# Another order of SyncE's transfers and of the low parts on POOL, in a WKV and FFN kernel

## The chip, the cores and the metric

One core of a Trainium2 chip runs the whole kernel. The metric is the device time of one execution in microseconds (us); smaller is better. The engines are PE (matmuls, with the weight loads of PE shown as PEld), DVE (vector), ACT (scalar), POOL (GpSimd) and SP (SyncE), which here only issues DMAs. Each engine works through its own instructions in order and waits on semaphores for the others.

## The reference

`x` and `ctx` are 64 batches of 256 tokens by 1024 channels, in float32. The reference does two residual blocks:

```python
x = x + wkv(w, u, k=layernorm(x), v=ctx)      # a recurrence over the tokens, per channel
x = x + ffn(layernorm(x))
# wkv: y_t = (sum of the decayed past exp(k) v, plus exp(u + k_t) v_t) / (the same without v)
# ffn: h @ W.T + a mixture of LoRA experts:
#      probs = softmax(h @ gate_w.T); the top 2 of 8, their weights summing to 1, times 16
#      + sum over the experts of weight * (h @ A_e.T) @ B_e.T
```

## The kernel before

**Tiles and stages.** A batch is two tiles of 128 tokens (j = 0, 1). A step `s` works on several batches at once: the wkv of batch s, the loads of s + 1 and s + 2, the second norm of batch s - 1, the FFN of batch s - 2. Each step has four quarters, q = 0 to 3. In the wkv a quarter is one pair of channel blocks (256 channels, with channels on partitions and tokens along the free axis); in the FFN two quarters make one tile, one for each half of the 1024 outputs (`out_ps[0]`, `out_ps[1]`). PE, ACT, POOL and DVE run the middle of the steps in a hardware loop of ten steps per turn; SP's steps are all written out. `s.ago(n)` is the batch of n steps ago, and `.real` says that it exists.

**The wkv of a pair.** DVE turns a pair of keys (`e_quad` to `e_t`) and of values (`ctx_sb` to `v_t`, L712). POOL's `keys` makes the key products (L372 `ek`, L380 `ekv`, for even pairs also L384 `num`). DVE sums over the tokens (L736) and adds the present (L746). ACT makes the reciprocal of `den` (L497, L499). POOL's `quotient` multiplies (for even pairs L396 first, then L400, which writes `y_t`).

**From the wkv to the FFN.** PE's `turn_y` transposes `y_t` back to tokens (L577): in quarter 0 tile 0 of the batch before, in quarter 1 tile 1, each in two halves; the first half takes pairs 0 and 1, the second pairs 2 and 3. DVE adds it to `x` (L761). ACT's `second_norm` makes `xn` and its fp16 part `x_half` (L491); POOL's `rest_x` (L406) makes the low part, the rest that fp16 leaves. SP's `turn_x` (L317) issues two transposing DMAs per tile, one for the fp16 part as soon as ACT is done, one for the low part as soon as POOL is done; both land in `x_parts`.

**The FFN.** PE's `project` (L585 to L587) makes gate and LoRA inputs and is the first that reads a tile of `x_parts`. `main` (L601 to L603) makes the outputs, three fp16 products each; `lora` (L608 to L610) adds the experts and ends each output half. DVE's `evacuate` (L753) adds a half to `x`. SP's `store` (L291) writes a tile out when both halves are in.

**What sets the order around the change.** All orders are written out by hand, in the function `step` of each engine; the only planner is the reader. In quarter 1 DVE's order is: turn the keys of pair 2, evacuate the first half of tile 0, turn the values of pair 2. In quarter 3 DVE turns the first keys of the next batch before it evacuates the first half of tile 1. SP issues all DMAs but the instruction fetches on one queue, so an issue stands behind all that were issued before it, and behind any wait that SP is in. `move_e` is 16 issues, `load_ctx` 4, `turn_x` 2, the others 1.

Of the kernel before, what the change touches and what calls it, by code (L numbers as in the profile page):

```python
# [89 lines left out]
def wait(eng, sem, value):  # L90

    if not isinstance(value, int) or value > 0:
        eng.wait_ge(sem, value)


def wkv_ffn(nc, x, ctx_in, w, u, W, gate_w, A, B, out):
# [29 lines left out]
    with ExitStack() as stack:  # L126
# [145 lines left out]
        @block.sync  # L272
        def _(sp):
            for m, row in enumerate((w, u)):
                sp.dma_start(wu_row[:, m, :].rearrange("k (a i) -> k a i", i=Q),
                             row.rearrange("(a k i) -> k a i", a=QUADS, i=Q)).then_inc(S["small_loaded"], 16)
            for j in range(J):
                sp.dma_start(xb[:, 0, j, :], x_v[0, j]).then_inc(x_loaded[0][j], 16)
            W_v = W.rearrange("(t p) h -> p t h", p=P)
            row = 0  # L280
            for n, stage in enumerate(w_stages):
                sp.dma_start(stage, W_v[:, row:row + stage.shape[1]]).then_inc(w_loaded[n], 16)
                row += stage.shape[1]
            sp.dma_start(a_stage, A.rearrange("e r h -> (e r) h")).then_inc(S["lora_loaded"], 16)
            sp.dma_start(gate_stage[0:NE], gate_w).then_inc(S["lora_loaded"], 16)
            sp.dma_start(b_rows[:, :, :],
                         B.rearrange("e (p t) r -> p e (t r)", t=CH)).then_inc(S["lora_loaded"], 16)

            def store(b, j):
                wait(sp, S["out_ready"], b.count(4, 2 * j + 2))  # L290
                sp.dma_start(out_v[b.index, j], xb[:, b.slot(SLOTS), j, :]).then_inc(stored[j], 16)  # L291

            def load_x(b, j):
                if b.loop is None:
                    wait(sp, S["exp_ready"], b.ago(2).count(2, j + 1))
                wait(sp, stored[j], b.ago(SLOTS).count(16, 16))
                sp.dma_start(xb[:, b.slot(SLOTS), j, :], x_v[b.index, j]).then_inc(x_loaded[b.slot(2)][j], 16)

            def load_ctx(b):
                for a in range(QUADS):  # L300
                    sp.dma_start(ctx_sb[a * Q:a * Q + Q, b.slot(2)], ctx_v[b.index, a]).then_inc(ctx_loaded[b.slot(2)], 16)  # L301

            def move_e(b):

                wait(sp, S["exp_ready"], b.count(2, 2))
                for a in range(QUADS):
                    for g in range(QUADS):
                        sp.dma_start(e_quad[a * Q:a * Q + Q, b.slot(2)].rearrange("i (j g) c -> i j g c", j=J)[:, :, g],  # L308
                                     e_nat[g * Q:g * Q + Q].rearrange("i j (a c) -> i j a c", a=QUADS)[:, :, a]
                                     ).then_inc(e_moved[b.slot(2)], 16)  # L310

            def turn_x(b, j):

                wait(sp, S["out_summed"], b.ago(1).count(4, 2 * j + 2))
                for part, ready in enumerate(("half_ready", "rest_ready")):
                    wait(sp, S[ready], b.count(2, j + 1))
                    sp.dma_start_transpose(x_parts[:, part, j], x_half[:, j, part]).then_inc(x_moved[j], 16)  # L317

            def step(s):
                if s.ago(3).real:  # L320
                    store(s.ago(3), 1)
                if s.loop is None and s.number == 1:
                    sp.wait_ge(S["set_split"], SETUP)
                if s.ago(-2).real:
                    load_x(s.ago(-2), 0)
                if s.ago(-1).real:
                    wait(sp, S["v_turned"], s.count(PAIRS, 0))
                    load_ctx(s.ago(-1))
                if s.ago(2).real:
                    turn_x(s.ago(2), 1)  # L330
                if s.ago(-2).real:
                    load_x(s.ago(-2), 1)
                if s.ago(-1).real:
                    move_e(s.ago(-1))
                if s.ago(1).real:
                    turn_x(s.ago(1), 0)
                if s.ago(2).real:
                    store(s.ago(2), 0)


            load_ctx(Batch(None, 0, NB))
            load_x(Batch(None, 1, NB), 0)
            move_e(Batch(None, 0, NB))
            load_x(Batch(None, 1, NB), 1)

            for n in range(0, NB + 3):
                step(Batch(None, n, NB))
            sp.wait_ge(stored[0], 16 * NB)
            sp.wait_ge(stored[1], 16 * NB)

        @block.gpsimd
        def _(pool):
# [12 lines left out]
            def keys(b, q):  # L365

                n, i = b.count(PAIRS, q + 1), q % 2
                if b.loop is None and b.number == 0 and q == 0:
                    pool.wait_ge(S["tables"], 3)
                wait(pool, S["e_turned"], n)  # L370
                wait(pool, S["den_ready"], b.count(2 * PAIRS, 2 * (q - 1)))
                nc.gpsimd.tensor_tensor(ek[:, i], e_t[:, i], grow[:, 2 * q:2 * q + 2, :], ALU.mult).then_inc(S["ek_ready"], 1)  # L372
                wait(pool, S["ek_ready"], n)
                wait(pool, S["v_turned"], n)
                wait(pool, S["y_turned"], b.ago(1).count(4, 0))
                if i:
                    wait(pool, S["num_ready"], b.count(PAIRS, q - 1))
                else:
                    wait(pool, S["p_ready"], b.count(2 * PAIRS, 2 * (q - 1)))
                nc.gpsimd.tensor_tensor(ekv[:, i], ek[:, i], v_t[:, i], ALU.mult).then_inc(S["ekv_ready"], 1)  # L380
                nc.gpsimd.tensor_copy(y_t[:, b.slot(2), 2 * q:2 * q + 2, 0:1], v_t[:, i, :, 0:1]).then_inc(S["y_first"], 1)
                if not i:
                    wait(pool, S["ekv_ready"], n)
                    nc.gpsimd.tensor_tensor(num[:, 0, :, 1:T], ekv[:, 0, :, 1:T],  # L384
                                            rho[:, 2 * q:2 * q + 2].unsqueeze(2).to_broadcast([P, 2, T - 1]),
                                            ALU.mult).then_inc(S["share_ready"], 1)

            def quotient(b, q):

                if q % 2:  # L390
                    wait(pool, S["num_ready"], b.count(PAIRS, q + 1))
                else:
                    half = b.count(PAIRS // 2, q // 2 + 1)
                    wait(pool, S["share_ready"], half)
                    wait(pool, S["p_ready"], b.count(2 * PAIRS, 2 * (q + 1)))
                    nc.gpsimd.tensor_tensor(num[:, 0, :, 1:T], num[:, 0, :, 1:T], past_sb[:, :, 1:T],  # L396
                                            ALU.add).then_inc(S["num_added"], 1)
                    wait(pool, S["num_added"], half)
                wait(pool, S["r_ready"], b.count(PAIRS, q + 1))
                nc.gpsimd.tensor_tensor(y_t[:, b.slot(2), 2 * q:2 * q + 2, 1:T], num[:, q % 2, :, 1:T], den[:, q % 2, :, 1:T],  # L400
                                        ALU.mult).then_inc(S["y_ready"], 1)

            def rest_x(b, j):

                wait(pool, S["half_ready"], b.count(2, j + 1))
                nc.gpsimd.tensor_tensor(x_half[:, j, 1, :], xn[:, j, :], x_half[:, j, 0, :], ALU.subtract).then_inc(S["rest_ready"], 1)  # L406

            def step(s):
                for q in range(PAIRS):
                    last = (s, q - 1) if q else (s.ago(1), PAIRS - 1)  # L410
                    if last[0].real:
                        quotient(*last)
                    if q == 0 and s.ago(2).real:
                        rest_x(s.ago(2), 1)
                    if q == 2 and s.ago(1).real:
                        rest_x(s.ago(1), 0)
                    coming = (s, q + 1) if q < PAIRS - 1 else (s.ago(-1), 0)
                    if coming[0].real:
                        keys(*coming)

            steps(pool, step)

        @block.scalar
# [464 lines left out]
```

## Time and profile before

| what | value |
|---|---|
| median of 3 runs | 1937.36 us (1936.59 to 1939.32) |
| the profiled execution | 1932.35 us |
| its span, first to last instruction | 1930.5 us |
| PE busy | 1828.7 us, 95% |
| DVE busy | 1755.7 us, 91% |
| ACT busy | 1625.0 us, 84% |
| POOL busy | 1554.3 us, 81% |
| granted clock of PE, mean over the span | 0.985 |

The busy shares are averages over the span; what a step waits for is read from the waits of an engine and from the instructions in order of time. A matmul's end is modelled, since matmuls are pipelined: PE's beat is read from the starts. In a row of the timeline a bracket such as `[0.31 <-DVE v_t L712]` says how long the engine was idle before that instruction, and what ended the wait; `issue` there means that nothing that the profile shows was waited for.

### The profile page before, as it was taken

What the parts mean: (1) busy time and instruction counts of PE and PEld (TensorE: products, weight loads), DVE (VectorE), ACT (ScalarE), POOL (GpSimd) and SP (SyncE); (2) the same over time, 40 slices, a digit from 0 to 9 for tenths busy, and PEclk for the clock granted to TensorE, in tenths of its full rate; (3) what the DMA queues carried; (4) which work ended last, traced back from release to release, by engine and by line L of the source; (5) the groups of instructions that cost most, each with busy time, mean ns of one, the idle gap of its engine ahead of it and who ended that gap; (6) DMA issues with size and microseconds to landing.
All of it is one profiled execution on the core that took longest, in us unless ns stands there. A gap on an engine that the chain in (4) does not pass through costs nothing.

```text
span 1930.5 us, 39003 instructions
## 1 busy us (share of the span) xinstructions
PE 1828.7 (95%) x11226; PEld 1009.2 (52%) x11226; DVE 1755.7 (91%) x4152; ACT 1625.0 (84%) x3353; POOL 1554.3 (81%) x1417
## 2 busy tenths in 40 slices
PE   3199999999999999999999999999999999999999
PEld 2155555555555555555555555555555555555554
DVE  6899999999999999999989999989999999999982
ACT  5788888889888889889888888888988888988852
POOL 1688888878888888888878888878888888888870
PEclk9599999999999999999999999999999999999999
DMA  9377887787777788678778778778778878877742
GB/s 240 93 168 184 177 198 181 182 186 186 178 189 187 181 182 189 180 186 198 182 171 201 181 173 198 185 173 193 185 176 192 193 175 185 200 180 184 173 96 66
DMA packets 461351, 343.79 MB, mean 178 GB/s; under 512 B 295080, under 2 KB 427176, under 8 KB 461104
## 3 DMA queue, kind: packets, MB, share of 16 engines
q1 hardware_dynamic: 461104, 340.96, 74.2%
q8 instruction: 98, 1.61, 0.3%
q14 instruction: 149, 1.22, 0.2%
HBM read 139.50 MB, written 67.11 MB: 107 GB/s over the span
## 4 chain that ended last, share of the span: by engine, by line
PE 47%; SPq 18%; DVE 17%; DMA 10%; issue 6%; POOL 2%; ACT 1%; DVEq 0%; POOLq 0%
PE out_ps L601 11%; PE out_ps L602 11%; PE out_ps L603 11%; DMA x_parts<-x_half 9%; SPq L317 7%; SPq L308 6%; SPq L301 3%; PE yx_ps L577 3%; DVE v_t L712 3%; DVE q_ps L736 2%; DVE xb L753 2%; DVE den L746 2%; PE hl_ps L585 2%; DVE p_ps L736 2%; POOL ek L372 2%
## 5 line engine op out<-in xcount | busy, mean ns | idle before, releaser
L601 PE MATMUL out_ps<-w_hi,x_parts 128*128 128x512 f16 x2048 | 777.6, 380 | 0.0
L602 PE MATMUL out_ps<-w_lo,x_parts 128*128 128x512 f16 x2048 | 777.6, 380 | 0.0
L603 PE MATMUL out_ps<-w_hi,x_parts 128*128 128x512 f16 x2048 | 777.4, 380 | 0.0
L372 POOL TENSOR_TENSOR ek<-e_t,grow 128x512 f32<-128x512 f32 x256 | 326.6, 1276 | 215.1 <-DVE e_t L712 215.1
L736 DVE TENSOR_TENSOR_SCAN q_ps<-own_ps,ek 128x255 f32<-128x255 f32 x512 | 327.2, 682 | 73.5 <-POOL ek L372 67.8
L380 POOL TENSOR_TENSOR ekv<-ek,v_t 128x512 f32<-128x512 f32 x256 | 325.9, 1273 | 52.4 <-DVE v_t L712 33.3
L400 POOL TENSOR_TENSOR y_t<-num,den 128x510 f32<-128x510 f32 x256 | 325.3, 1271 | 31.8 <-ACT den L499 12.8
L603 PEld LDWEIGHTS out_ps<-w_hi,x_parts 128*128 128x128 f16 x2048 | 200.2, 98 | 242.2 <-issue 0.6
L601 PEld LDWEIGHTS out_ps<-w_hi,x_parts 128*128 128x128 f16 x2048 | 200.4, 98 | 191.8 <-issue 0.6
L602 PEld LDWEIGHTS out_ps<-w_lo,x_parts 128*128 128x128 f16 x2048 | 200.3, 98 | 186.4 <-issue 0.5
L406 POOL TENSOR_TENSOR x_half<-xn,x_half 128x1024 f16<-128x1024 f32 x128 | 273.4, 2136 | 18.2 <-ACT x_half L491 18.2
L746 DVE SCALAR_TENSOR_TENSOR den<-ek,rho,q_ps 128x255 f32<-128x255 f32 x512 | 222.9, 477 | 5.0
L753 DVE SCALAR_TENSOR_TENSOR xb<-out_ps,sc,xb 128x512 f32<-128x512 f32 x256 | 184.8, 723 | 43.2 <-PE out_ps L610 32.3
L585 PE MATMUL hl_ps<-ag,x_parts 128*128 128x136 f16 x1024 | 189.0, 224 | 35.6 <-DMA x_parts<-x_half 28.7
L586 PE MATMUL hl_ps<-ag,x_parts 128*128 128x136 f16 x1024 | 188.7, 224 | 0.0
L587 PE MATMUL hl_ps<-ag,x_parts 128*128 128x136 f16 x1024 | 188.7, 224 | 0.0
L712 DVE STREAM_TRANSPOSE e_t<-e_quad 128x512 f32<-128x512 f32 x256 | 180.4, 705 | 0.0
L577 PE MATMUL yx_ps<-ident,y_t 128*128 128x128 f32 x1024 | 155.5, 275 | 25.3 <-POOL y_t L400 25.0
L712 DVE STREAM_TRANSPOSE v_t<-ctx_sb 128x512 f32<-128x512 f32 x256 | 179.3, 700 | 0.0
L761 DVE SCALAR_TENSOR_TENSOR xb<-yx_ps,xb 128x512 f32<-128x512 f32 x256 | 166.2, 684 | 4.2 <-PE yx_ps L577 4.2
L497 ACT ACTIVATE den<-den 128x510 f32<-128x510 f32 x256 | 158.0, 617 | 14.1 <-DVE den L746 7.6
L577 PEld LDWEIGHTS yx_ps<-ident,y_t 128*128 128x128 f32 x1024 | 128.9, 142 | 75.3 <-POOL y_t L400 25.8
(120 smaller groups left out, 3372.4 us busy)
## 6 DMA issues: line engine op xcount, KB each, us to landing
xb<-in_x_dram SPq DMA_DIRECT2D x128, 512.0 KB, 5.0
ctx_sb<-in_ctx_dram SPq DMA_DIRECT2D x256, 256.0 KB, 6.8
e_quad<-e_nat SPq DMA_DIRECT2D x1024, 64.0 KB, 2.0
out_dram<-xb SPq DMA_DIRECT2D x128, 512.0 KB, 3.0
x_parts<-x_half SPq DMA_TRANSPOSE x256, 3.9
xb<-in_L_ffn_W_dram SPq DMA_DIRECT2D x1, 2048.0 KB, 9.5
xn<-in_L_ffn_W_dram SPq DMA_DIRECT2D x1, 1024.0 KB, 11.7
x_parts<-in_L_ffn_W_dram SPq DMA_DIRECT2D x1, 1024.0 KB, 13.7
```

Source lines behind the costliest of these rows:

```text
L372: nc.gpsimd.tensor_tensor(ek[:, i], e_t[:, i], grow[:, 2 * q:2 * q + 2, :], ALU.mult).then_inc(S["ek_ready"], 1)
L380: nc.gpsimd.tensor_tensor(ekv[:, i], ek[:, i], v_t[:, i], ALU.mult).then_inc(S["ekv_ready"], 1)
L400: nc.gpsimd.tensor_tensor(y_t[:, b.slot(2), 2 * q:2 * q + 2, 1:T], num[:, q % 2, :, 1:T], den[:, q % 2, :, 1:T], ALU.mult).then_inc(S["y_r ...
L406: nc.gpsimd.tensor_tensor(x_half[:, j, 1, :], xn[:, j, :], x_half[:, j, 0, :], ALU.subtract).then_inc(S["rest_ready"], 1)
L577: mm = nc.tensor.transpose(to, y_t[:, b.slot(2), HC * h + c, j * P:j * P + P], ident[:, :])
L585: nc.tensor.matmul(hl_ps[:, 0:AG], x_hi[:, j, k, :], ag_hi[:, k, :], start=(k == 0), stop=False)
L601: nc.tensor.matmul(out_ps[o][:, :], x_hi[:, j, k, :], w_hi[:, k, at], start=(k == 0), stop=False)
L602: nc.tensor.matmul(out_ps[o][:, :], x_hi[:, j, k, :], w_lo[:, k, at], start=False, stop=False)
L603: nc.tensor.matmul(out_ps[o][:, :], x_lo[:, j, k, :], w_hi[:, k, at], start=False, stop=False)
L712: nc.vector.transpose(dst[:, q % 2].rearrange("p c (g i) -> p c g i", i=Q), src[:, b.slot(2), :, 2 * q * Q:2 * q * Q + 2 * Q].rearrange("p ...
L736: nc.vector.tensor_tensor_scan(out=dst[:, c, 1:T], data0=decay_ps[:, 2 * q + c:2 * q + c + 1].to_broadcast([P, T - 1]), data1=src[:, q % 2 ...
L746: nc.vector.scalar_tensor_tensor(dst[:, q % 2, c, 1:T], src[:, q % 2, c, 1:T], rho[:, 2 * q + c:2 * q + c + 1], past[:, c, 1:T], ALU.mult, ...
```

## The change

Two orders are changed, and nothing is added or taken away.

On SP, the two transposing transfers of tile 1 (`turn_x(s.ago(2), 1)`) move from behind the load of tile 0 and the four context loads to ahead of them, right behind the store that opens the step. The 16 moves of `e_nat` (`move_e`) move ahead of the load of tile 1, so that this load now stands between them and the transposing transfers of tile 0.

On POOL, the low part of tile 0 (`rest_x(s.ago(1), 0)`) stays in quarter 2 and moves ahead of the quotient of pair 1. The low part of tile 1 moves from quarter 0 of the next step, where it stood behind the quotient of pair 3, to the end of quarter 3, behind the first keys of the next batch and so ahead of that quotient. It is for the same batch as before: `s.ago(2)` in the next step is `s.ago(1)` in this one.

```diff
@@ SP, step
                 if s.loop is None and s.number == 1:
                     sp.wait_ge(S["set_split"], SETUP)
+                if s.ago(2).real:
+                    turn_x(s.ago(2), 1)
                 if s.ago(-2).real:
                     load_x(s.ago(-2), 0)
                 if s.ago(-1).real:
                     wait(sp, S["v_turned"], s.count(PAIRS, 0))
                     load_ctx(s.ago(-1))
-                if s.ago(2).real:
-                    turn_x(s.ago(2), 1)
+                if s.ago(-1).real:
+                    move_e(s.ago(-1))
                 if s.ago(-2).real:
                     load_x(s.ago(-2), 1)
-                if s.ago(-1).real:
-                    move_e(s.ago(-1))
                 if s.ago(1).real:
                     turn_x(s.ago(1), 0)
@@ POOL, step
                 for q in range(PAIRS):
+                    if q == 2 and s.ago(1).real:
+                        rest_x(s.ago(1), 0)
                     last = (s, q - 1) if q else (s.ago(1), PAIRS - 1)
                     if last[0].real:
                         quotient(*last)
-                    if q == 0 and s.ago(2).real:
-                        rest_x(s.ago(2), 1)
-                    if q == 2 and s.ago(1).real:
-                        rest_x(s.ago(1), 0)
                     coming = (s, q + 1) if q < PAIRS - 1 else (s.ago(-1), 0)
                     if coming[0].real:
                         keys(*coming)
+                    if q == 3 and s.ago(1).real:
+                        rest_x(s.ago(1), 1)
```

## Rows read from the trace of the kernel before

**Rows 1.** Waits of PE, 100 to 1860 us: total, times, longest.
```profile
PE hl_ps L585 <- DMA x_parts<-x_half: 14.5, 25, 1.4
PE hl_ps L585 <- issue: 6.6, 4, 1.9
```

**Rows 2.** Timeline of PE: start us, length us, engine, line, operation.
```profile
106.80 0.27 PE L577 MATMUL yx_ps<-ident,y_t 128*128 128x128 f32 x1
...
900.95 0.23 PE L585 MATMUL hl_ps<-ag,x_parts 128*128 128x136 f16 x1
...
906.70 0.60 PE L577 MATMUL yx_ps<-ident,y_t 128*128 128x128 f32 x4
...
914.81 0.38 PE L609 MATMUL out_ps<-b_lo,hw_hi 128*128 128x512 f16 x1
915.02 0.38 PE L610 MATMUL out_ps<-b_hi,hw_lo 128*128 128x512 f16 x1
...
916.25 0.23 PE L585 MATMUL hl_ps<-ag,x_parts 128*128 128x136 f16 x1 [0.19 <-DMA x_parts<-x_half]
...
1849.59 0.27 PE L577 MATMUL yx_ps<-ident,y_t 128*128 128x128 f32 x1
```

**Rows 3.** Timeline of POOL, one step from 904 to 934 us.
```profile
904.46 1.27 POOL L400 TENSOR_TENSOR y_t<-num,den 128x510 f32<-128x510 f32 x1
905.69 2.15 POOL L406 TENSOR_TENSOR x_half<-xn,x_half 128x1024 f16<-128x1024 f32 x1
907.78 1.29 POOL L372 TENSOR_TENSOR ek<-e_t,grow 128x512 f32<-128x512 f32 x1
...
916.95 1.27 POOL L380 TENSOR_TENSOR ekv<-ek,v_t 128x512 f32<-128x512 f32 x1 [0.31 <-DVE v_t L712]
...
922.60 1.29 POOL L372 TENSOR_TENSOR ek<-e_t,grow 128x512 f32<-128x512 f32 x1
...
928.95 1.28 POOL L372 TENSOR_TENSOR ek<-e_t,grow 128x512 f32<-128x512 f32 x1 [1.00 <-DVE e_t L712]
930.50 1.28 POOL L380 TENSOR_TENSOR ekv<-ek,v_t 128x512 f32<-128x512 f32 x1 [0.27 <-DVE v_t L712]
...
932.85 1.28 POOL L400 TENSOR_TENSOR y_t<-num,den 128x510 f32<-128x510 f32 x1
```

**Rows 4.** Timeline of DVE in the same step.
```profile
915.44 0.75 DVE L753 SCALAR_TENSOR_TENSOR xb<-out_ps,sc,xb 128x512 f32<-128x512 f32 x1 [0.16 <-PE out_ps L610]
...
923.92 1.28 DVE L736 TENSOR_TENSOR_SCAN q_ps<-own_ps,ek 128x255 f32<-128x255 f32 x2 [1.12 <-POOL ek L372]
...
928.16 0.71 DVE L712 STREAM_TRANSPOSE e_t<-e_quad 128x512 f32<-128x512 f32 x1
```

**Rows 5.** Timeline of PE and POOL in another step.
```profile
1366.83 0.27 PE L577 MATMUL yx_ps<-ident,y_t 128*128 128x128 f32 x1
...
1392.77 1.28 POOL L400 TENSOR_TENSOR y_t<-num,den 128x510 f32<-128x510 f32 x1
```

**Rows 6.** Timeline where PE's transposition waited for a late quotient.
```profile
706.64 1.27 POOL L400 TENSOR_TENSOR y_t<-num,den 128x510 f32<-128x510 f32 x1 [2.12 <-issue]
...
708.04 0.20 PEld L577 LDWEIGHTS yx_ps<-ident,y_t 128*128 128x128 f32 x2 [0.33 <-issue]
```

**Rows 7.** POOL's waits; one window, busy us by engine, then PE's granted clock.
```profile
POOL y_t L400 <- issue: 9.3, 4, 2.5
...
987.00:989.07 2.07, 0.14 (x1) 0.00 (x1) 0.90 (x2) 1.00 (x1) 1.04 (x1) 1.00 0.05 12
```

**Rows 8.** Timeline of SP's issues in one step (x: how many issues).
```profile
902.58 0.34 SPq L291 DMA_DIRECT2D out_dram<-xb  x1
...
905.91 6.94 SPq L317 DMA_TRANSPOSE x_parts<-x_half  x2
...
924.42 2.63 SPq L317 DMA_TRANSPOSE x_parts<-x_half  x2
```

**Rows 9.** Timeline of POOL before the first full step.
```profile
104.64 1.27 POOL L400 TENSOR_TENSOR y_t<-num,den 128x510 f32<-128x510 f32 x1
```

## Prediction

> **What bounds the kernel now.** I read five views in this order. First the shares of busy time in the table: two engines are busy over nine tenths of the span, PE and DVE, so for everything that is moved I have to ask which of them waits for it. Second, PE's waits from 100 to 1860 us, the steady part: there are only two groups, both in front of `project` (L585), 25 waits for `x_parts` with 14.5 us together and 4 waits with 6.6 us at the back edge of the hardware loop [rows 1]. Everything else on PE goes back to back. Third, PE's own beat. As its mark I take the second `turn_y` of the first quarter (L577: tile 0, pairs 2 and 3 of the batch before), and call its start T. T is at 106.80 for batch 1 and at 1849.59 for batch 62 [rows 2]: 61 intervals in 1742.79 us, 28.57 us each. PE's waits explain little of that. The view draws a matmul 0.38 us long where the next one starts 0.21 us later [rows 2], so each wait may be 0.17 us longer than it is drawn: 21.1 + 29 x 0.17 = 26.0 us, 0.43 a step. PE alone would beat at 28.57 - 0.43 = 28.14 us.
>
> Fourth, POOL around T. The last `quotient` of a batch (pair 3, L400) starts at 904.46 and is 1.27 us long, so it ends at 905.73 [rows 3]; PE turns that pair at 906.70 [rows 2]. That is 0.97 us of slack. Right behind this quotient stands the low part of tile 1 (L406): 905.69 to the next key at 907.78, 2.09 us of POOL's time [rows 3]. Fifth, SP: a store, loads and context, then two transposing transfers that take 6.94 us to issue, then a load and the 16 moves of `e_nat` up to 924.42, and there the other two transposing transfers in only 2.63 us [rows 8].
>
> **The change, part by part.**
>
> *SP's part.* It moves `turn_x` of tile 1 ahead of `load_x` and `load_ctx`, and `move_e` ahead of the second `load_x`; the same 28 issues of a step stand in another order. Today the transfers of tile 1 are issued 3.3 us behind the store of 902.58, behind 1.5 MB of loads, and take 3.5 us each where those behind the moves take 1.3 [rows 8]: they wait for the queue. Ahead of the loads I price them at 1.3, as soon as the low part exists, so they land some us before PE wants them. All that this can give is PE's waits for `x_parts`: 14.5 + 25 x 0.17 = 18.8 us [rows 1]. The loads that come later cost nothing by who reads them: the context of the next batch is first turned by DVE in the last quarter, the `x` tiles are for two batches ahead. `move_e` stays behind the context in both orders.
>
> *POOL's part, tile 0.* Its low part goes in front of the quotient of pair 1 instead of behind it. Both stand between the products of pair 2 and the key of pair 3, so that key starts when it did; cost nothing.
>
> *POOL's part, tile 1.* Its low part goes from behind the quotient of pair 3 to ahead of it. POOL's sum is the same, and the next key stays where it was. But pair 3 is done 2.09 us later, at 905.73 + 2.09 = 907.82, where PE wanted it at 906.70. So PE waits. Whether once or in every step depends on whether DVE and POOL may run ahead of PE. They may not: there is a closed ring through the three engines. I add it up on the step that begins at T = 906.70:
> - PE, in order, from T to the last matmul of the first output half (L610 at 915.02): 8.32 us [rows 2].
> - DVE waits for just that one: the first `evacuate` of tile 0 begins at 915.44, released by PE: 0.42 [rows 4].
> - Behind it in DVE's order stands `turn_values` of pair 2, and POOL's product of pair 2 (L380) waits for that, 916.95, released by DVE's `v_t`: 1.51 [rows 3].
> - POOL, in order, up to the key of pair 3 (L372 at 922.60): 5.65, with pair 1's quotient and tile 0's low part in it [rows 3].
> - DVE's scan of pair 3 at 923.92: 1.32; then DVE, in order, up to the turn of the next batch's first key, 928.16: 4.24 [rows 4].
> - POOL's key at 928.95: 0.79; its product at 930.50: 1.55; the quotient of pair 3 at 932.85: 2.35; its end 1.28 later, 934.13 [rows 3].
>
> From T to the end of pair 3 that is 27.43 us. 0.27 of it is a wait of POOL for `v_t` [rows 3]; another step shows 1366.83 to 1394.05, 27.22 us [rows 5], and I take this one. From the end of a late quotient to PE's transposition go 0.13 us, 707.91 to 708.04 [rows 6]. So the ring has 27.35 us now, stays under PE's 28.14 and does not show. The change puts the 2.09 us of the low part into it: **29.44 us**, over PE's 28.14. From then on the ring sets the beat, PE waits some 29.44 - 28.14 = 1.3 us at `turn_y` in each step, and what SP's part saves (0.3 us a step) is swallowed by that wait.
>
> *Back edges.* Four times POOL loses time right in front of that quotient, 9.3 us in all, released by issue [rows 7]. The gap lies in the ring and I take it whole; if it passes under the low part it is 0. PE's 6.6 us there [rows 1] pass beside it. PE's clock I leave as it is: in 2.07 us around a back edge in which PE worked 0.14 us the granted clock is 1.00, the 2.4 GHz level [rows 7], and the new waits are shorter.
>
> *Start and end.* Before the first T the quotient of pair 3 starts at 104.64 [rows 9]; with the low part first it ends 2.09 + 1.27 later, at 108.00, and T comes at 108.13 instead of 106.80: +1.3. After batch 62 no keys of a next batch stand ahead of the low part, so the last steps go at PE's beat as before: 0.
>
> *The sum.* 61 x 29.44 = 1795.8, with 9.3 for the back edges 1805.1, against 1742.8 now: +62.3; with the start +63.6. On the profiled execution's 1932.35 us this gives 1996. That execution was 5.0 us below the median of the runs shown (1937.36); on the median the sum is 2001.0, and since a median is asked I take that.
>
> *Its bounds.* Below: the back edges hide under the low part (-9.3) and the runs lie as low as the profiled execution (-5.0): 1987. Above: PE's 6.6 us of back edges come on top, and each wait costs one matmul's 0.21 more [rows 2], since a weight load that has waited too is no longer ahead of its matmul, 61 x 0.21 = 12.8: 2020.
>
> **The rivals.**
>
> *The low part is covered (faster).* If POOL stood far enough ahead of PE, only the gain of SP's part would be left: 1937.4 - 18.8 = 1919. It decides at a slack of 2.09 + 0.13 = 2.2 us before T. For it: POOL idles elsewhere in the step, 1.00 us before the key of 928.95 [rows 3]. Against it: that idle time ends with DVE's turn, a link of the ring; the slack is 0.97; and each link is a semaphore or an engine's order. Chance 0.06.
>
> *The other tile's transfers come late (slower still).* Tile 0's two transposing transfers now stand straight behind a load of 512 KB. If they then cost 6.94 us instead of 2.63: SP issues the second transfer of tile 1 from T - 1.35 (the low part's end) to T, needs at most 2.99 for load and context (902.92 to 905.91) and 11.57 for the moves and a load (912.85 to 924.42) [rows 8], and is at T + 14.6; 6.94 later at 21.5; and PE started 3.4 after the last such issue (912.85, 916.25) [rows 2, 8], so 24.9. PE on its own beat wants `project` 5.75 before its next T (900.95 to 906.70) [rows 2], at 28.14 - 5.75 = 22.4, and has 1.3 to spare: 1.2 us a step, 73 in all, 2074. At the short price they are there at 20.6. What stands ahead is a third of the bytes, and a third of the extra 4.31 still makes 22.0, in time. Chance 0.05. The Trainium skill, DMA: Bandwidth & Descriptors, section Queues, rings and completion order, says that each DMA engine takes its descriptors in ring order. By that rule these transfers do wait for the load's bytes, as the 6.94 against 2.63 agrees with; the full extra would give this rival's 2074.
>
> *It cancels (within 0.2%).* If only 1.2 of the 2.09 us reached the ring, it would beat at today's 28.57: 1937. Nothing in the rows cuts that instruction in two. Chance 0.02.
>
> **How the numbers follow.** Forecast 0.87, rivals 0.06, 0.05 and 0.02. A measurement of this kernel can tell about 0.2% from no change. Faster 0.06, same 0.02, slower 0.92. The bounds of the forecast, 1987 to 2020, hold most of its 0.87; I set the range a little wider, 1984 to 2024, for links of the ring that vary by a few hundredths of a us.
>
> **What would show it.** In the changed kernel PE waits at L577 for POOL's `y_t` in nearly every step, about 1.1 us each as drawn, 60 to 75 us in sum, and hardly at L585 for `x_parts`; T to T is 29.4 us; POOL has the low part of tile 1 directly ahead of the quotient of pair 3; DVE's waits for PE's L610 and POOL's for `v_t` grow by about 1 us a step; tile 1's transfers are issued in 1.3 us each, the second after a wait for POOL's low part. I am wrong in the ring if T to T stays near 28.2, and wrong in the queue if PE still waits at L585 by more than now.

## The result, and the profile after

The changed kernel takes 1998.63 us in the median (1996.57 to 2000.44), the kernel before, run beside it, 1936.97 us (1935.88 to 1939.32). The ratio is 1.0316, with a 95% interval from 1.0298 to 1.0334: slower by 61.7 us on the medians, where 63.6 were predicted.

| what | after |
|---|---|
| the profiled execution | 2000.44 us |
| its span, first to last instruction | 1998.6 us |
| PE busy | 1844.6 us, 92% |
| DVE busy | 1761.2 us, 88% |
| ACT busy | 1624.6 us, 81% |
| POOL busy | 1554.8 us, 78% |
| granted clock of PE, mean over the span | 0.981 |

The engines do the same work: POOL's busy time moved by 0.5 us, DVE's by 5.5, and PE's by 15.9 as drawn. The busy shares fell because the span grew. Where PE's new idle time sits is told by its waits from 100 to 1860 us (total, times, longest), the view of [rows 1]:

```profile
PE yx_ps L577 <- POOL y_t L400: 64.2, 56, 3.2
PE hl_ps L585 <- issue: 8.5, 4, 2.3
```

The 25 waits for `x_parts` of [rows 1] are gone, and a group that was not there stands in their place: PE waits for POOL's quotient in nearly every step. Only the 4 waits at the back edges are left of the old ones, 1.9 us longer in sum.

The next fence follows one step around the ring, in the timelines of PE, DVE and POOL; its rows answer to those of [rows 2 to 4]:

```profile
941.10 0.66 PE L577 MATMUL yx_ps<-ident,y_t 128*128 128x128 f32 x4 [1.11 <-POOL y_t L400]
...
949.90 0.75 DVE L753 SCALAR_TENSOR_TENSOR xb<-out_ps,sc,xb 128x512 f32<-128x512 f32 x1 [0.62 <-PE out_ps L610]
...
951.40 1.27 POOL L380 TENSOR_TENSOR ekv<-ek,v_t 128x512 f32<-128x512 f32 x1 [0.77 <-DVE v_t L712]
...
957.07 1.28 POOL L372 TENSOR_TENSOR ek<-e_t,grow 128x512 f32<-128x512 f32 x1
...
958.38 1.28 DVE L736 TENSOR_TENSOR_SCAN q_ps<-own_ps,ek 128x255 f32<-128x255 f32 x2 [1.12 <-POOL ek L372]
...
962.62 0.71 DVE L712 STREAM_TRANSPOSE e_t<-e_quad 128x512 f32<-128x512 f32 x1
...
963.41 1.28 POOL L372 TENSOR_TENSOR ek<-e_t,grow 128x512 f32<-128x512 f32 x1 [0.99 <-DVE e_t L712]
964.76 1.28 POOL L380 TENSOR_TENSOR ekv<-ek,v_t 128x512 f32<-128x512 f32 x1
...
967.12 2.14 POOL L406 TENSOR_TENSOR x_half<-xn,x_half 128x1024 f16<-128x1024 f32 x1
969.22 1.27 POOL L400 TENSOR_TENSOR y_t<-num,den 128x510 f32<-128x510 f32 x1
...
970.54 0.66 PE L577 MATMUL yx_ps<-ident,y_t 128*128 128x128 f32 x4 [1.11 <-POOL y_t L400]
```

From start to start the links are 8.80 (PE, with the hand-over to DVE), 1.50, 5.67, 1.31, 4.24, 0.79, 1.35, 2.36, 2.10 (the low part) and 1.32 us (the quotient and the hand-over to PE): 29.44 in all, and 970.54 - 941.10 is 29.44. The low part of tile 1 now stands between the last product's work and the quotient that PE waits for. POOL ends that quotient at 970.49 and PE starts 0.05 later. In [rows 3] the same quotient was 0.97 us early.

The whole run, by T and by what interrupts it, in the timeline of PE:

```profile
108.11 1.11 PE L577 MATMUL yx_ps<-ident,y_t 128*128 128x128 f32 x4 [3.18 <-POOL y_t L400]
...
999.99 0.66 PE L577 MATMUL yx_ps<-ident,y_t 128*128 128x128 f32 x4 [1.11 <-POOL y_t L400]
...
1024.54 0.23 PE L585 MATMUL hl_ps<-ag,x_parts 128*128 128x136 f16 x1 [1.96 <-issue]
...
1031.96 0.60 PE L577 MATMUL yx_ps<-ident,y_t 128*128 128x128 f32 x4
...
1917.63 0.66 PE L577 MATMUL yx_ps<-ident,y_t 128*128 128x128 f32 x4 [1.08 <-POOL y_t L400]
```

T goes from 108.11 to 1917.63, 1809.52 us for the 61 intervals, where the prediction had 1805.1. Of them 56 lie between 29.38 and 29.45. The first is 32.51. The four with a back edge are 32.22, 32.35, 31.97 (999.99 to 1031.96) and 32.03. Two of these places, and the stretch behind one, in the view of windows (busy us of PE, PEld, DVE, ACT and POOL with counts, then PE's granted clock, the DMA share, GB/s):

```profile
107.40:114.23 6.83, 6.12 (x17) 2.83 (x18) 4.72 (x11) 1.74 (x3) 4.51 (x5) 0.50 0.87 205
...
1025.60:1029.01 3.41, 3.41 (x16) 1.76 (x14) 3.24 (x10) 2.76 (x7) 3.06 (x3) 0.50 0.73 200
1029.01:1032.00 2.99, 2.99 (x18) 1.65 (x17) 2.95 (x8) 2.83 (x8) 2.40 (x3) 1.00 1.44 135
```

At these pauses of PE the granted clock falls to 0.50, the 1.2 GHz level, and then returns to 1.00: from 107.4 us, within the wait of 3.18 us that ends at the first T, and behind each of the four back edges. In the kernel before, the clock is at 1.00 from 115 to 1920 us.

The waits of the other two engines in the ring, 100 to 1860 us:

```profile
POOL y_t L400 <- ACT den L499: 75.2, 59, 4.1
POOL ekv L380 <- DVE v_t L712: 47.3, 62, 0.9
...
POOL y_t L400 <- issue: 2.0, 4, 0.7
...
DVE xb L761 <- PE yx_ps L577: 40.4, 65, 1.1
DVE xb L753 <- PE out_ps L610: 36.6, 59, 0.6
```

The same rows of the kernel before, but for POOL's waits by `issue`, which were 9.3 us [rows 7]; DVE's wait at L761 had no row in that stretch:

```profile
POOL ekv L380 <- DVE v_t L712: 32.7, 73, 1.5
...
POOL y_t L400 <- ACT den L499: 6.7, 16, 0.7
...
DVE xb L753 <- PE out_ps L610: 18.9, 41, 1.3
```

POOL's wait for `den` has grown most. It stands at the quotient of pair 0, some 5 us behind T (at 946.09 in the step above), and is not in the ring: POOL waits once more, 2.00 us for DVE, before the key of pair 2. SP, one step (the rows answer to [rows 8]):

```profile
936.56 4.52 SPq L317 DMA_TRANSPOSE x_parts<-x_half  x2
...
943.71 11.11 SPq L308 DMA_DIRECT2D e_quad<-e_nat  x16
954.92 0.52 SPq L297 DMA_DIRECT2D xb<-in_x_dram  x1
955.55 3.01 SPq L317 DMA_TRANSPOSE x_parts<-x_half  x2
```

Tile 1's two transfers take 4.52 us, with a wait for POOL's low part inside: the second is issued from 939.84, when that part is done, and takes 1.23. Tile 0's take 3.01 behind the load, 2.63 in [rows 8].

### The profile page after: what moved, and what is told of

The parts are those of the page before. It is cut to its first block, busy times and chain, and to the rows that moved or that the text cites. A ratio compares the mean times of both kernels' runs of the same rounds, so it can differ in the third digit from the quotient of the medians.

```text
span 1998.6 us, 38998 instructions
## 1 busy us (share of the span) xinstructions
PE 1844.6 (92%) x11226; PEld 1012.1 (51%) x11226; DVE 1761.2 (88%) x4152; ACT 1624.6 (81%) x3353; POOL 1554.8 (78%) x1417
## 4 chain that ended last, share of the span: by engine, by line
DVE 44%; PE 35%; issue 14%; POOL 5%; DMA 1%; DVEq 0%; ACT 0%; SPq 0%; POOLq 0%
PE out_ps L601 9%; PE out_ps L602 9%; PE out_ps L603 9%; DVE v_t L712 8%; DVE q_ps L736 7%; DVE den L746 6%; PE yx_ps L577 5%; DVE e_t L712 5%; DVE xb L753 5%; DVE past_sb L736 4%; POOL ek L372 4%; DVE p_ps L736 4%; DVE num L746 2%; DVE w_second L808 1%; PE out_ps L610 1%
## 5 line engine op out<-in xcount | busy, mean ns | idle before, releaser
L577 PE MATMUL yx_ps<-ident,y_t 128*128 128x128 f32 x1024 | 159.1, 279 | 91.6 <-POOL y_t L400 91.4
L761 DVE SCALAR_TENSOR_TENSOR xb<-yx_ps,xb 128x512 f32<-128x512 f32 x256 | 175.6, 686 | 49.4 <-PE yx_ps L577 46.4
L577 PEld LDWEIGHTS yx_ps<-ident,y_t 128*128 128x128 f32 x1024 | 124.6, 142 | 158.8 <-POOL y_t L400 119.1
```

The costliest lines, as they stand in the source:

```text
L577: mm = nc.tensor.transpose(to, y_t[:, b.slot(2), HC * h + c, j * P:j * P + P], ident[:, :])
```

## The experiments

All ratios are to the kernel before, run beside them.

**The two parts apart.** The first kernel, e1, has POOL's part alone, with SP's order of the kernel before; the second, e2, SP's part alone, with POOL's order of the kernel before. e1 against the changed kernel:

```diff
-                if s.ago(2).real:
-                    turn_x(s.ago(2), 1)
                 if s.ago(-2).real:
                     load_x(s.ago(-2), 0)
...
                     load_ctx(s.ago(-1))
+                if s.ago(2).real:
+                    turn_x(s.ago(2), 1)
+                if s.ago(-2).real:
+                    load_x(s.ago(-2), 1)
                 if s.ago(-1).real:
                     move_e(s.ago(-1))
-                if s.ago(-2).real:
-                    load_x(s.ago(-2), 1)
```

> Only POOL's part of the change; SP's order is that of before. The ring theory (tile 1's low part stands in a ring of PE, DVE and POOL) expects the whole loss here: T to T 29.4 us, about 1999 us (1990 to 2006), PE waiting for POOL's quotient in nearly every step, and the waits of PE for x_parts gone although SP's order is the old one, since PE comes 1.3 us later to each project. The rival (the new order of SP's queue costs the time, by transfers that come late) expects no loss: about 1937 us.

Measured: 1998.9 us (1995.01 to 2002.85), ratio 1.0314 (1.0289 to 1.0339); the median of T to T is 29.42. PE's waits, 112 to 1840 us:

```profile
PE yx_ps L577 <- POOL y_t L400: 58.5, 54, 1.2
...
PE hl_ps L585 <- issue: 8.5, 4, 2.6
...
PE hl_ps L585 <- DMA x_parts<-x_half: 1.4, 3, 0.9
```

The whole loss is POOL's part. With SP in its old order PE's waits for `x_parts` all but vanish too, since PE comes later: in the full change SP's part had nothing left to save.

e2 against the changed kernel:

```diff
-                    if q == 2 and s.ago(1).real:
-                        rest_x(s.ago(1), 0)
                     last = (s, q - 1) if q else (s.ago(1), PAIRS - 1)
                     if last[0].real:
                         quotient(*last)
+                    if q == 0 and s.ago(2).real:
+                        rest_x(s.ago(2), 1)
+                    if q == 2 and s.ago(1).real:
+                        rest_x(s.ago(1), 0)
...
-                    if q == 3 and s.ago(1).real:
-                        rest_x(s.ago(1), 1)
```

> Only SP's part of the change; POOL's order is that of before. The ring theory expects no wait of PE for the quotient and the waits for x_parts gone: 18.8 us off 1937, about 1918 us (1912 to 1926), T to T 28.1 us but for the back edges of the loop. The rival (SP's queue) expects the loss of the full change here: about 1999 us. If tile 0's transfers behind the load of 512 KB are late, PE still waits at project and it ends at 1937 or above.

Measured: 1932.18 us (1929.19 to 1935.08), ratio 0.9971 (0.9960 to 0.9983): a gain of some 6 us, a third of the 18.8; the expected 1918 was missed. PE's waits, 112 to 1840 us:

```profile
PE hl_ps L585 <- issue: 12.1, 4, 3.5
PE hl_ps L585 <- DMA x_parts<-x_half: 5.2, 13, 1.3
```

and a window behind the second back edge, columns as above:

```profile
700.70:704.11 3.41, 2.82 (x25) 2.83 (x26) 1.35 (x2) 1.26 (x2) 1.71 (x3) 0.50 0.43 161
```

Two things ate the rest. 5.2 us of waits for `x_parts` stay, in 13 steps, and all 13 are in front of tile 0's `project`. Of the 25 waits of [rows 1], 15 with 9.7 us were tile 1's and 10 with 4.8 us tile 0's: the new order takes away tile 1's alone. And the back edges grew: PE's waits there are 12.1 us where they were 6.6 [rows 1], the clock is low behind each, and the four intervals take 131.3 us together (32.67, 33.15, 32.43 and 33.07) where they took 124.6 (31.32, 30.45, 31.53 and 31.29). That is 6.7 us lost in four steps, and the other 57 steps save as much: from T(1) to T(62) the two traces are even, 1742.81 us against 1742.79. The 6 us show in the medians, since the profiled execution of before, 1932.35 us, is the fastest of that kernel on record.

**Which of POOL's two moves.** e3 is the changed kernel with the low part of tile 1 behind the quotient again; tile 0's stays ahead of its quotient.

```diff
                     if last[0].real:
                         quotient(*last)
+                    if q == 0 and s.ago(2).real:
+                        rest_x(s.ago(2), 1)
...
-                    if q == 3 and s.ago(1).real:
-                        rest_x(s.ago(1), 1)
```

> The full change with one step undone: tile 1's low part stands behind the quotient of pair 3 again; tile 0's stays ahead of the quotient of pair 1, SP's order is the new one. The ring theory expects the same as with SP's part alone, about 1918 us (1912 to 1926), because tile 0's low part stays between the same two instructions of POOL. A rival in which tile 0's low part delays the key of pair 3 expects more than that, by up to 61 x 1.2 = 73 us.

Measured: 1932.06 us (1929.1 to 1933.89), ratio 0.9964 (0.9948 to 0.9981), the same as SP's part alone (the expected 1918 was missed here too). So moving tile 0's low part costs nothing that shows, and the one moved step of tile 1 makes the whole loss.

**Half of the step.** In e4, against the changed kernel, the low parts are made in two instructions of 512 columns each. For tile 1 the first half stands ahead of the quotient, the second behind it; the semaphore counts follow.

```diff
-            def rest_x(b, j):
+            def rest_x(b, j, h):
...
+                at = slice(h * HALF, h * HALF + HALF)
...
+                nc.gpsimd.tensor_tensor(x_half[:, j, 1, at], xn[:, j, at], x_half[:, j, 0, at],
+                                        ALU.subtract).then_inc(S["rest_ready"], 1)
...
+                        rest_x(s.ago(1), 0, 0)
+                        rest_x(s.ago(1), 0, 1)
...
+                        rest_x(s.ago(2), 1, 1)
...
+                        rest_x(s.ago(1), 1, 0)
```

> The full change with the low parts made in two instructions of 512 columns each; of tile 1 the first half stands ahead of the quotient of pair 3 and the second behind it. A half should take 1.1 us. The ring theory expects the ring of 27.35 plus 1.1, 28.45 us from T to T: 61 x 1.0 us less than the full change, about 1938 us (1930 to 1948). If it were a mere lateness of one quotient against PE's slack of 0.97 us and no ring, PE would wait 0.1 us in a step, and it would be near 1924 us. If any low part ahead of the quotient cost the same, it would stay near 1999 us.

Measured: 1951.48 us (1947.67 to 1956.15), ratio 1.0078 (1.0056 to 1.0099); the median of T to T is 28.60. The timeline of POOL in one step (the low part is line 407 here):

```profile
910.46 1.15 POOL L407 TENSOR_TENSOR x_half<-xn,x_half 128x512 f16<-128x512 f32 x1
911.58 1.26 POOL L400 TENSOR_TENSOR y_t<-num,den 128x510 f32<-128x510 f32 x1
...
925.55 2.29 POOL L407 TENSOR_TENSOR x_half<-xn,x_half 128x512 f16<-128x512 f32 x2
927.78 1.29 POOL L400 TENSOR_TENSOR y_t<-num,den 128x510 f32<-128x510 f32 x1
```

A half costs 1.12 us, 910.46 to 911.58, and tile 0's two halves 2.23 where the whole cost 2.09. With these the ring has 27.35 + 1.12 + 0.14 = 28.61, as measured. The ring answers to the size of what stands in it, and the sum is additive. The time is above the expected 1938 us first because the beat is 28.60 and not 28.45: 0.15 us in each of 61 steps, 9 us. The back edges add to it: 30.66, 32.84, 32.87 and 32.32 us, 14.3 over four steps of 28.60, where the changed kernel has 10.8 over its own. The low clock stands behind the last three. PE waits almost the same time at the first and the last, 2.32 and 2.33 us, so the low clock is the difference that shows between them: 30.66 us without it, 32.32 with it, 1.7 us.

**Another place for tile 0's low part.** If the ring runs from POOL's product of pair 2 over the key of pair 3, tile 0's low part can leave it by going behind that key and its product. e5 against the changed kernel:

```diff
-                    if q == 2 and s.ago(1).real:
-                        rest_x(s.ago(1), 0)
                     last = (s, q - 1) if q else (s.ago(1), PAIRS - 1)
...
                         keys(*coming)
+                    if q == 2 and s.ago(1).real:
+                        rest_x(s.ago(1), 0)
                     if q == 3 and s.ago(1).real:
                         rest_x(s.ago(1), 1)
```

> The full change, and in addition tile 0's low part moved in quarter 2 from ahead of the quotient of pair 1 to behind the key products of pair 3. Tile 1's low part stays ahead of the quotient of pair 3. The ring theory: 2.09 us leave the link from the product of pair 2 to the key of pair 3, but POOL's own order from that key to the next batch's first key grows to 5.35 + 2.09 = 7.44, against 6.35 by way of DVE, so 1.09 come back: ring 28.44 us, about 1938 us (1930 to 1950). If the loss were only the order at the quotient of pair 3 and not a ring, nothing would change: about 1999 us.

Measured: 1991.37 us (1985.22 to 1995.18), ratio 1.0273 (1.0237 to 1.0309); the median of T to T is 29.26, 0.18 less than in the changed kernel. The expectation missed. Timelines of PE, DVE and POOL in one step:

```profile
932.69 0.66 PE L577 MATMUL yx_ps<-ident,y_t 128*128 128x128 f32 x4 [0.61 <-POOL y_t L400]
...
941.49 0.75 DVE L753 SCALAR_TENSOR_TENSOR xb<-out_ps,sc,xb 128x512 f32<-128x512 f32 x1 [0.62 <-PE out_ps L610]
...
947.91 0.70 DVE L712 STREAM_TRANSPOSE v_t<-ctx_sb 128x512 f32<-128x512 f32 x1
...
948.75 1.27 POOL L380 TENSOR_TENSOR ekv<-ek,v_t 128x512 f32<-128x512 f32 x1 [0.91 <-POOL ek L372]
...
950.10 2.14 POOL L406 TENSOR_TENSOR x_half<-xn,x_half 128x1024 f16<-128x1024 f32 x1
...
958.53 2.13 POOL L406 TENSOR_TENSOR x_half<-xn,x_half 128x1024 f16<-128x1024 f32 x1
960.62 1.26 POOL L400 TENSOR_TENSOR y_t<-num,den 128x510 f32<-128x510 f32 x1
...
961.94 0.66 PE L577 MATMUL yx_ps<-ident,y_t 128*128 128x128 f32 x4 [0.66 <-POOL y_t L400]
```

The ring has a second branch, which I had not summed. From the evacuation at 941.49 DVE works on in its order to the values of pair 3, which it turns at 947.91; POOL's product of pair 3 reads them and starts at 948.75, 0.14 us after their end, 948.61. (The bracket names POOL's own key there, which ended 0.91 us before.) From 948.75 POOL has no idle time to the end of the quotient at 961.88, and both low parts stand in that stretch. 8.80 + 7.26 + 13.13 + 0.06 = 29.25. Whatever stands on POOL behind that product is in this branch; taking tile 0's low part out of one branch only put it into the other. PE also waits 13.9 us for `x_parts` here, in 10 steps at the start and around the back edges, all at tile 0, whose low part is now made later.

**The back edges.** With the loop's unrolling at 30 no back edge is taken. e6 is the changed kernel with it, e10 the kernel before.

```diff
-UNROLL = 10
+UNROLL = 30
```

> The full change with ten steps per turn of the hardware loop made thirty, so that the loop runs once and its back edge is never taken. Theory: each of the four back edges cost 32.1 instead of 29.44 us from T to T in the changed kernel, part of it because PE's granted clock fell to 0.5 for 3.41 us behind each: 10.8 us off, about 1988 us (1984 to 1992), with the granted clock at 1.00 all through the steady part. The rival (the clock falls because of the new wait at turn_y in each step) expects low stretches all the same.

> The kernel before with thirty steps per turn of the loop: no back edge. Theory: its four back edges took 124.6 us for four beats of 28.4, so 11 us less, about 1927 us (1922 to 1932). Then SP's part without back edges would be worth some 13 us, nearer to the 18.8 us of waits that PE has for x_parts. The rival (the waits for x_parts grow where the loop gives the queue no pause) expects no gain: 1935 to 1940.

Measured: the changed kernel 1988.17 us (1986.80 to 1989.08), ratio 1.0248 (1.0214 to 1.0281), 10.5 us less than with back edges; T to T is 29.40 to 29.45 from the second interval on. The kernel before 1927.51 us (1925.84 to 1931.81), ratio 0.9957 (0.9943 to 0.9971). Of the changed kernel, PE's waits from 112 to 1840 us, and two windows, columns as above:

```profile
PE yx_ps L577 <- POOL y_t L400: 63.3, 58, 1.1
```

```profile
110.40:113.81 3.41, 3.41 (x9) 1.21 (x8) 3.38 (x8) 0.43 (x1) 3.09 (x4) 0.50 0.94 237
114.00:1980.00 1866.00, 1799.49 (x11047) 982.52 (x11046) 1670.16 (x3988) 1549.73 (x3226) 1499.06 (x1358) 1.00 0.77 174
```

The low clock of the steady part goes away with the back edges, and the ring's waits stay: PE's pauses of 1.1 us in every step do not bring it about. It stays behind the long wait at the first T, so that is a cost of its own. Without back edges the two medians are 60.7 us apart, and the two traces 60.4 from T(1) to T(62).

**What SP's part is worth by itself.** Three more kernels have POOL's order of before. In e7 only tile 1's transfers move; the moves of `e_nat` stay behind the load, so tile 0's transfers stand behind the moves as before. e8 is e7 and e9 is e2, each with the unrolling at 30. e7 against the kernel before:

```diff
+                if s.ago(2).real:
+                    turn_x(s.ago(2), 1)
                 if s.ago(-2).real:
                     load_x(s.ago(-2), 0)
...
                     load_ctx(s.ago(-1))
-                if s.ago(2).real:
-                    turn_x(s.ago(2), 1)
```

> Of the change only that tile 1's transposing transfers go ahead of the loads; the moves of e_nat stay behind the load of tile 1, and POOL's order is that of before. With SP's whole part PE still waited for tile 0 in some twenty steps, 8.7 us in all outside the back edges. Theory: those come from tile 0's transfers behind the load of 512 KB, and go when the load stands ahead of the moves again: about 1924 us (1919 to 1929). The rival (the moves and the context that now meet in the queue make them late) expects no gain: about 1932 us.

> SP's whole part of the change, POOL's order of before, thirty steps per turn of the loop, so that no back edge is taken. Theory: with ten steps the four back edges took 131.3 us for four beats of 28.3, with PE's granted clock at 0.5 behind each; without them 18 us less than SP's part alone (1932), about 1914 us (1909 to 1922), and no low clock in the steady part. The rival (as in the kernel with tile 1 first and thirty steps, the moves of e_nat land late where no back edge gives the queue a pause) expects 1925 to 1932 and DVE or ACT waiting for the transfers into e_quad.

> Tile 1's transfers first, moves behind the load, POOL's order of before, and thirty steps per turn of the loop, so that no back edge is taken. Theory: the four back edges cost 131.3 us for four beats that would be 28.3 each, with SP's part alone; so about 18 us less than the same kernel with ten steps per turn, some 1907 us (1900 to 1913). If the lost time at a back edge is an instruction fetch that comes anyway, it gains less.

Measured: e7 1924.19 us (1920.66 to 1925.75), ratio 0.9924 (0.9899 to 0.9948). PE's waits, 112 to 1840 us:

```profile
PE hl_ps L585 <- issue: 10.5, 4, 3.0
...
PE hl_ps L585 <- DMA x_parts<-x_half: 0.3, 1, 0.3
```

The waits for `x_parts` are all but gone, and the time is the expected 1924. The only difference in order from e2 is that the load of tile 1 and the moves have changed places, so that tile 0's transfers stand behind the moves again: the 5.2 us that stayed in e2, all at tile 0, came with the load in front of them. e9 takes 1921.55 us (1919.89 to 1922.81), ratio 0.9918 (0.9899 to 0.9937), 6.0 us under the kernel before with the same unrolling and above the expected 1914, with PE's row

```profile
PE hl_ps L585 <- DMA x_parts<-x_half: 11.1, 20, 1.3
```

All 20 are at tile 0.

e8 takes 1928.46 us (1923.99 to 1931.03), ratio 0.9934 (0.9915 to 0.9954): no gain over e7, a miss. The waits of ACT and PE, 112 to 1840 us:

```profile
ACT e_nat L464 <- DMA e_quad<-e_nat: 62.1, 46, 4.1
...
PE hl_ps L585 <- DMA x_parts<-x_half: 9.1, 11, 1.9
```

In e7 the first of these was 15.5 us in 25 waits. Without back edges ACT waits four times as long for the moves, which still stand behind the load, and waits of PE for `x_parts` are back. Why it is so only here was not tried.

The fastest versions are e9 and e7, both 0.8% under the kernel before; e7 moves one call, two issues, and keeps the loop.

## Why the prediction came out as it did

- **The ring.** Shown. 29.44 us were predicted and 29.44 are the rule; its links agree to within 0.1 us each, but for the one from POOL's key to its product: 1.55 us in the list of the prediction, 1.35 in the changed kernel, where POOL's wait for `v_t` of [rows 3] is gone. The prediction had taken that wait off by going by its other step. With half of the low part in it the beat is 28.60 where the same sum gives 28.61, and with tile 1's low part back behind the quotient the loss is gone. But the ring was summed along one branch only. That branch was the longest in the changed kernel, and the other came out when e5 took the low part of tile 0 off the first.
- **Tile 0's low part at nothing.** Shown by e3 beside e2, 1932.06 and 1932.18 us.
- **SP's part at 18.8 us, swallowed.** That it is swallowed is shown by e1. The size was wrong: alone it gives some 6 us with back edges (e2) and 6.0 without (e9 against e10). The step that failed is "All that this can give is PE's waits for `x_parts`: 14.5 + 25 x 0.17 = 18.8 us", taken as a value that would be got in full. The waits at tile 1 go and those at tile 0 stay, since its transfers now stand behind a load: the two take 3.3 us to issue in e2 where they took 2.6 (medians of the steps; the longest 4.9 and 3.9), and 5.3 us in place of 4.5 from the first issue to the last landing. PE's longer pauses at the back edges take the rest. The second rival had the mechanism of the late transfers; its price of 4.31 us was too high, against 0.6 in the changed kernel's median step (3.2 against 2.6), and the ring hides it there. By the rule that the prediction cites from the Trainium skill, DMA: Bandwidth & Descriptors, section Queues, rings and completion order, these transfers wait for the load's bytes; the traces agree in direction, with these 0.6 us. The value for the rival in which the low part is covered, 1919, was too low for the same reasons: by e2 that kernel would be near 1932.
- **Back edges at 9.3 us, PE's clock left as it is.** The size came near, 128.57 - 4 x 29.44 = 10.8 us, but both reasons failed. "I take it whole" of POOL's gap: most of it passed under the low part, since POOL's waits by issue in front of that quotient are 2.0 us where they were 9.3. "PE's clock I leave as it is": the granted clock is 0.50 for 3.41 us behind every back edge, and PE's own waits there are 8.5 us. These steps got longer by PE's pauses and clock more than by POOL's gap. At the 1.7 us that the low clock cost in e4, an estimate, it makes 6.8 of the 10.8. e6 shows the sum: 10.5 us less on the medians without back edges.
- **Start and end.** T(1) came at 108.11, forecast for 108.13. The step behind it took 32.51 us and not 29.44: 3.07 us that were in no term, with PE's clock at 0.50 from 107.4 to 114.2 us. Other runs with the low part in that place bear out that this is the clock's: where it is at 0.50 for 6.83 us (e1) this step is 2.9 us over the beat, where it is for 3.41 (e6) 1.7, and where it stays at 1.00 (e4, e5) 0.1 or less. From T(62) to the end of the span it took 80.9 us before (1849.59 to 1930.5) and 81.0 after, so nothing at the end is right.
- **The total.** The profiled execution went from 1932.35 to 2000.44, 68.1 us; the working's 63.6 lack the 3.07 of the start and 1.5 of the back edges. On the medians it is 61.7, since the profiled execution of before was the lowest shown and that of after is the highest: part of the closeness of 2001.0 and 1998.63 is chance.
- **The signs in the profile.** PE's 60 to 75 us at L577 are 64.2, and no wait for `x_parts` stands in the steady part. One sign was wrong: the waits of DVE for L610 and of POOL for `v_t` grew by 17.7 and 14.6 us, some 0.3 and 0.2 a step, not 1. The rest of DVE's new idle time stands one link earlier in its order, at L761, where it now waits for `turn_y` itself (40.4 us). SP's wait for POOL's low part came as told (136.8 us in 65 waits in the whole run, 18.5 in 5 before).

What stays open: why PE's waits at the back edges grow from 6.6 us to 8.5 in the changed kernel and in e1, and to 10.5 to 12.6 in e2, e3, e4 and e7, and why the clock falls behind some of these pauses and not behind others of the same length.

## What to carry to other kernels

Before a step is moved ahead of another on an engine, close the ring: add up every link from the waiting engine back to itself, by starts, through engine orders and semaphores alike, along each branch, and hold it against the beat of the busiest engine; the small slack in front of the consumer (0.97 us here) says how little fits. A producer with idle time can still be in such a ring, since its idle time ends with a link. Try the parts of a change alone: here moving one tile's transfers alone gained 0.8%, and a low part moved along with them cost four times as much.

## What was not expected of the hardware

- Behind a back edge PE's granted clock is 0.50 for 3.41 us in several kernels (four of four times in the changed kernel, in e2 and in e3, once for 6.83 us there; three of four in e1, e4 and e7), after waits of 1.96 to 3.54 us. In the kernel before, after waits of up to 1.94 us, it stays at 1.00; and it does so behind one wait of 2.97 us in e7 and one of 2.32 in e4. These are the two states that the Trainium skill names in TensorE: Matmul & The Clock Gate, Part 1, 1.2 and 2.4 GHz.
- A low part in two halves costs 2.23 us and in one instruction 2.09: splitting costs 0.14.
- Two transposing transfers take 2.6 us to issue behind the 16 moves (before), 3.2 to 3.3 behind a 512 KB load (changed kernel, e2), and 6.7 behind a load and the context (before); all medians of the steps.
